# Decoder block on one core: layer norm statistics from a row total and ScalarE squares, tanh gates, a joined first transfer and new instruction lists

### What does this kernel compute?

```python
x = _layernorm(x + attn(x, Wq, Wk, Wv, Wo, Wg1, Wg2, norm_weight))
x = _layernorm(x + xattn(x, token_ids, ctx, ctx, ctx))
x = _layernorm(x + ffn(x, conv_w, Wq, Wk, Wv, Wg, router_w, Wout))

# attn: 16 heads of 16; q, k = rope(silu(x @ W)); linear attention with decay, in chunks of 128 rows
gate = x @ Wg1 @ Wg2
o = o * sigmoid(gate)
o = o * rsqrt(mean(o * o, per head) + 1e-6) * norm_weight
return o @ Wo

# xattn: each token goes to one of 4 experts, chosen by its id
y = (silu(x @ Wg[e].T) * (x @ Wu[e].T)) @ Wd[e].T

# ffn: a step of convolution over 4 positions, then attention over these 4 with a two-way router,
#      a norm per head, a silu gate, and a projection
out = (silu(g) * headnorm(o)) @ Wout
```

### What does the change do?

- Layer norm: the residual addition on VectorE also returns the row total; ScalarE squares `total - 256 * x` and returns its row sum, which is 256^3 times the variance. `bn_stats` and `bn_aggr` go.
- The third residual is added by VectorE out of PSUM; the identity product goes. The last scaling reads SBUF in place of PSUM.
- The gate is `1 + tanh(gate / 2)`, twice the sigmoid; the epsilon of the head norm is multiplied by 4.
- The first tile of x and the query weights come in one transfer; four products of zeros run ahead of it.
- All lists of steps and `BANKS` are new. On VectorE, the marking of the experts is now first; the rank product has left the PSUM banks that the first scores take.

```diff
-            def ln_stats(n, i, xin):
-                eng.wait_ge(S_(f"ln{n}_sum"), i + 1)
-                eng.bn_stats(stats[:, n, i, :], xin).then_inc(S_(f"ln{n}_bn"), 1)
-                eng.wait_ge(S_(f"ln{n}_bn"), i + 1)
-                eng.bn_aggr(agg[:, n, i, :], stats[:, n, i, :]).then_inc(S_(f"ln{n}_stats"), 1)
+            def add_rows(n, i, out, a, b):
+                eng.scalar_tensor_tensor(out=out, in0=a, scalar=1.0, in1=b, op0=ALU.mult, op1=ALU.add,
+                                         accum_out=total[:, n, i:i + 1]).then_inc(S_(f"ln{n}_sum"), 1)

             def residual1(i):
-                eng.tensor_tensor(x1[:, i, :], place("wo", i)[:, 0:D], x_sb[:, i, :], ALU.add)\
-                   .then_inc(S_("ln0_sum"), 1)
-                ln_stats(0, i, x1[:, i, :])
+                add_rows(0, i, x1[:, i, :], place("wo", i)[:, 0:D], x_sb[:, i, :])

+            def spread_of(n, i):          # ScalarE
+                eng.wait_ge(S_(f"ln{n}_sum"), i + 1)
+                eng.activation(h1[:, i, :], x1[:, i, :], ACT.Square, scale=-float(D), bias=total[:, n, i:i + 1],
+                               accum_out=spread[:, n, i:i + 1]).then_inc(S_(f"ln{n}_spread"), 1)

             def ln_root(n, i):            # GpSimd
-                eng.wait_ge(S_(f"ln{n}_stats"), i + 1)
-                eng.tensor_scalar(rstd[:, n, i:i + 1], agg[:, n, i, 1:2], LN_EPS, None, ALU.add)\
+                eng.wait_ge(S_(f"ln{n}_spread"), i + 1)
+                eng.tensor_scalar(rstd[:, n, i:i + 1], spread[:, n, i:i + 1], SPREAD, LN_EPS, ALU.mult, ALU.add)\
                    .then_inc(S_(f"ln{n}_rstd"), 1)

             def stats3(g):                # VectorE
-                    eng.bn_stats(stats[:, 2, i, :], place("fout", g)[:, (l - l0) * D:(l - l0 + 1) * D])\
-                       .then_inc(S_("ln2_bn"), 1)
-                    eng.wait_ge(S_("ln2_bn"), i + 1)
-                    eng.bn_aggr(agg[:, 2, i, :], stats[:, 2, i, :]).then_inc(S_("ln2_stats"), 1)
+                    add_rows(2, i, y[:, i, :], place("fout", g)[:, (l - l0) * D:(l - l0 + 1) * D], h2[:, i, :])

             def project_out(g):           # TensorE
-                    eng.matmul(dst, ident, h2[:, L * c + l, :], start=True, stop=False)
                     for k in range(KT):
                         last = eng.matmul(dst, fT[...], f_out[:, k, :],
-                                          start=False, stop=(k == 1))
+                                          start=(k == 0), stop=(k == 1))

-            def sigmoid_gate(c):
-                eng.activation(gate[...], place("gate", c)[:, :, 0:D], ACT.Sigmoid)
+            def tanh_gate(c):
+                eng.activation(gate[...], place("gate", c)[:, :, 0:D], ACT.Tanh, scale=0.5)

             def gate_o(i):
-                eng.tensor_tensor(og[:, i, :], place("back", i)[:, 0:D], gate[:, i, :], ALU.mult)\
+                eng.scalar_tensor_tensor(out=og[:, i, :], in0=gate[:, i, :], scalar=1.0, in1=place("back", i)[:, 0:D],
+                                         op0=ALU.add, op1=ALU.mult)\

             def load_first_tile():
-                eng.dma_start(xT[:, 0, :, :], two(xt_d[:, 0:KT * P])).then_inc(S_("xT_in0"), 16)
-                eng.dma_start(wts[:, W_Q:W_K], w_d[:, W_Q:W_K]).then_inc(S_("wq_in"), 16)
+                eng.dma_start(wts[:, W_X:W_K], w_d[:, W_X:W_K]).then_inc(S_("first_in"), 16)

             def proj_qk(i):
                 if i == 0:
-                    eng.wait_ge(S_("wq_in"), 16)
-                    project(dst[:, 0:D], xT[:, 0, :, :], w_q)
+                    eng.wait_ge(S_("zeros"), 1)
+                    for _ in range(WARM):     # WARM = 4
+                        eng.matmul(dst[:, 0:D], zeros[:, 0:P], zeros[:, :], start=True, stop=True)
+                    eng.wait_ge(S_("first_in"), 16)
+                    project(dst[:, 0:D], turned_x(0), w_q)
...
             # VectorE's list
-            rope_cos(0)
             mark_experts()
+            rope_cos(0)
+            rope_cos(1)
             rope_add(0)
-            rope_cos(1)
+            place_tokens()
             rope_add(1)
...
             # TensorE's list, its end
-            sum_pairs(0)
             project_b(7)
-            sum_pairs(1)
-            sum_pairs(2)
-            sum_pairs(3)
-            sum_pairs(4)
             transpose_f(0)
             transpose_f(1)
             project_out(0)
+            sum_pairs(2)
+            project_out(1)
+            sum_pairs(3)
+            sum_pairs(4)
             transpose_f(2)
-            project_out(1)
             project_out(2)
             transpose_f(3)
             transpose_f(4)
```

More of the change, by code:

```diff
@@ L24 @@
 LN_EPS, RMS_EPS = 1e-5, 1e-6
+SPREAD = 1.0 / D ** 3
 C_ROPE = 0
@@ L39 @@
 C_END = C_TRIL + L * L * H
-W_Q, W_K = 0, KT * D
-W_V = 2 * KT * D
+W_X = 0
+W_Q = W_X + KT * P
+W_K = W_Q + KT * D
+W_V = W_K + KT * D
 W_G1 = W_V + KT * D
@@ L58 @@
 SLOTS = 7
+WARM = 4
 ITEMS = [(0, 1), (1, 3), (3, 5), (5, 7)]
@@ L103 @@
 BANKS = [
[L104 to L127, removed]
+    [("qk", 1), ("gate", 0), ("scores", 0), ("turn", 3), ("scores", 2), ("scores", 4), ("onT", 0), ("gate", 1),
+     ("state", 3), ("onT", 3), ("att", 5), ("scores", 7), ("att", 7), ("onT", 4), ("xsT", 1), ("down", 0),
+     ("h2T", 0), ("fvk", 3), ("fT", 1), ("sums", 3)],
@@ new lines @@
+    [("gate", 0), ("scores", 0), ("state", 0), ("att", 0), ("scores", 2), ("v", 3), ("qk", 7), ("scores", 4),
+     ("back", 3), ("gate", 1), ("turn", 6), ("back", 4), ("scores", 7), ("xsT", 2), ("up", 2), ("down", 4),
+     ("down", 6), ("h2T", 1), ("fvk", 1), ("sums", 1), ("fout", 3)],
+    [("gate", 0), ("scores", 0), ("qk", 6), ("scores", 2), ("turn", 4), ("scores", 4), ("gate", 1), ("wo", 1),
+     ("wo", 2), ("scores", 7), ("back", 6), ("onT", 5), ("wo", 5), ("onT", 6), ("up", 1), ("xsT", 4), ("h2T", 4),
+     ("h2T", 6), ("fproj", 6), ("fout", 4)],
@@ new lines @@
+    [("qk", 3), ("gate", 0), ("turn", 0), ("scores", 0), ("scores", 2), ("back", 1), ("scores", 4), ("gate", 1),
+     ("onT", 2), ("wo", 3), ("scores", 7), ("wo", 6), ("up", 0), ("up", 3), ("down", 3), ("xsT", 7), ("up", 7),
+     ("fproj", 1), ("fproj", 5), ("fT", 2), ("fout", 2)],
+    [("qk", 0), ("v", 0), ("turn", 1), ("scores", 1), ("state", 1), ("scores", 3), ("att", 3), ("scores", 5),
+     ("scores", 6), ("turn", 7), ("xsT", 0), ("wo", 7), ("xsT", 3), ("up", 4), ("h2T", 3), ("h2T", 5), ("fvk", 7),
+     ("sums", 2)],
@@ new lines @@
+    [("low", 0), ("qk", 4), ("scores", 1), ("back", 0), ("att", 1), ("scores", 3), ("turn", 5), ("att", 4),
+     ("wo", 0), ("scores", 5), ("scores", 6), ("back", 5), ("v", 7), ("wo", 4), ("down", 2), ("up", 5),
+     ("down", 7), ("fvk", 0), ("fproj", 2), ("fvk", 4), ("h2T", 7), ("fproj", 7), ("fvk", 6), ("fout", 1), ("fT", 3)],
+    [("v", 1), ("turn", 2), ("scores", 1), ("low", 1), ("scores", 3), ("v", 4), ("v", 5), ("state", 2),
+     ("scores", 5), ("scores", 6), ("v", 6), ("att", 6), ("xsT", 6), ("up", 6), ("h2T", 2), ("fvk", 2),
+     ("sums", 0), ("sums", 4), ("fT", 4)],
@@ L128 @@
+    [("qk", 2), ("rank", 0), ("qk", 5), ("v", 2), ("scores", 1), ("scores", 3), ("att", 2), ("back", 2),
+     ("onT", 1), ("scores", 5), ("scores", 6), ("back", 7), ("onT", 7), ("down", 1), ("xsT", 5), ("down", 5),
+     ("fproj", 0), ("fproj", 3), ("fproj", 4), ("fvk", 5), ("fT", 0), ("fout", 0)],
 ]
@@ L319, in freed @@
             if kind == "fout":
-                return [normed(2, j) for j in range(finished(i) - GROUPS[i][2] + GROUPS[i][1], finished(i))] + \
-                    [("ln2_bn", finished(i))]
+                return [("ln2_sum", finished(i))]
             if kind == "h2T":
@@ L416, in _ @@
             load_tokens_of(0)
-            load_tokens_of(1)
             load_values_weights()
-            load_output_weights()
             load_constants()
             load_ffn()
+            load_tokens_of(1)
+            clear_sorted(0)
+            load_rows(1)
             choose(0, 0)
-            choose(0, 2)
             clear_sorted(1)
[L425 to L431, removed]
-            load_rows(0)
[L433 to L438, removed]
+            load_rows(0)
             choose(0, 1)
             fetch(0, 1)
-            choose(1, 2)
+            choose(0, 3)
+            fetch(0, 3)
+            choose(1, 0)
+            choose(0, 2)
+            fetch(0, 0)
+            choose(1, 2)
+            load_output_weights()
+            load_slots(0, 0)
+            load_slots(0, 1)
+            load_slots(0, 2)
+            load_slots(0, 3)
+            choose(1, 1)
+            fetch(0, 2)
             fetch(1, 0)
@@ L518, in ln_shift @@
                 eng.wait_ge(S_(f"ln{n}_rstd"), 2 * i + 2)
-                eng.tensor_scalar(shift[:, n, i:i + 1], agg[:, n, i, 0:1], rstd[:, n, i:i + 1], -1.0,
+                eng.tensor_scalar(shift[:, n, i:i + 1], total[:, n, i:i + 1], rstd[:, n, i:i + 1], -1.0 / D,
                                   ALU.mult, ALU.mult).then_inc(S_(f"ln{n}_shift"), 1)
```

(261 more changed lines are left out.)

224 lines of the change are left out of this document (106 added, 118 removed).

### What did one profiled run look like?

How to read it: one execution, slowest core, us unless ns; L and a number is a source line. 1 busy time by engine, 2 the same in 40 slices (tenths; PEclk the granted TensorE clock), 3 DMA queues, 4 the chain that set the end, 5 groups by cost and what they waited for, 6 DMA issues and landing times. The chain is left out here.

```text
span 171.9 us, 3508 instructions
## 1 busy us (share of the span) xinstructions
PE 142.7 (83%) x1172; PEld 110.6 (64%) x1172; DVE 122.3 (71%) x311; ACT 79.0 (46%) x178; POOL 90.3 (53%) x160
## 2 busy tenths in 40 slices
PE   0698938997799798979999799899899982589980
PEld 0554525885666576859998699576766871368860
DVE  0059986797799998988644035648999999986451
ACT  2023652349475256443525674683686421305071
POOL 5545996002107598725760067548866820472763
PEclk9999987999999999999999999999999999659999
DMA  4990005589000001137294953323000000000024
GB/s 118 387 432 13 0 0 181 175 239 366 30 6 0 0 2 34 65 122 243 79 308 147 322 190 123 113 73 93 0 0 4 2 0 0 0 0 0 2 90 154
DMA packets 11490, 17.67 MB, mean 103 GB/s; under 512 B 1233, under 2 KB 8017, under 8 KB 11345
## 3 DMA queue, kind: packets, MB, share of 16 engines
q1 hardware_dynamic: 10272, 14.97, 25.6%
q0 software_dynamic: 768, 2.10, 3.8%
q10 hardware_dynamic: 432, 0.39, 0.9%
HBM read 11.69 MB, written 5.77 MB: 102 GB/s over the span
## 5 line engine op out<-in xcount | busy, mean ns | idle before, releaser
L497 POOL TENSOR_TENSOR early<-early 128x256 f32<-128x256 f32 x16 | 13.7, 878 | 18.5 <-ACT early L741 16.7
L1525 PE MATMUL psum<-wts,uT 128*128 128x400 f32 (+2 forms) x72 | 20.5, 425 | 1.0 <-ACT uT L855 0.6
L1140 DVE TENSOR_TENSOR early<-psum,con 128x1024 f32<-128x1024 f32 x16 | 18.7, 1216 | 2.0 <-PE psum L1588 1.6
L1727 PE MATMUL psum<-early,con 128*128 128x256 f32 x40 | 12.2, 459 | 6.7 <-POOL early L601 4.5
L1525 PE MATMUL psum<-wts,early 128*128 128x256 f32 x40 | 12.0, 441 | 6.0 <-DMA wts<-weights 6.0
L1525 PEld LDWEIGHTS psum<-wts,uT 128*128 128x128 f32 x72 | 12.5, 190 | 6.6 <-issue 2.2
L554 POOL DMA_INDIRECT og<-ys_d,pos x8 | 8.0, 998 | 13.8 <-DMA ys_d<-ys 12.0
L1727 PEld LDWEIGHTS psum<-early,con 128*128 128x128 f32 x40 | 8.7, 229 | 9.6 <-issue 8.3
L1212 DVE TENSOR_TENSOR aT<-zsil,psum 128x512 f32<-128x512 f32 (+1 forms) x8 | 5.0, 619 | 13.8 <-ACT zsil L831 9.3
L1121 DVE TENSOR_TENSOR early<-early 128x512 f32<-128x512 f32 x8 | 6.5, 809 | 11.1 <-ACT early L741 11.1
L1588 PE MATMUL psum<-early 32*128 32x128 f32 x256 | 10.2, 300 | 4.9 <-DVE pos L1096 3.0
(11 more groups left out here) (161 smaller groups left out, 370.1 us busy)
## 6 DMA issues: line engine op xcount, KB each, us to landing
xs_d<-zeros SPq DMA_DIRECT2D x2, 896.0 KB, 5.9
slot_w<-experts SPq DMA_DIRECT2D x7, 256.0 KB, 3.8
xs<-xs_d SPq DMA_DIRECT2D x6, 256.0 KB, 3.4
ys_d<-ys SPq DMA_DIRECT2D x6, 256.0 KB, 2.9
wts<-weights SPq DMA_DIRECT2D x1, 1426.0 KB, 9.4
x_sb<-x_rows SPq DMA_DIRECT2D x2, 512.0 KB, 7.0
x_sb<-experts SPq DMA_DIRECT2D x4, 256.0 KB, 3.2
out<-x SPq DMA_DIRECT2D x8, 128.0 KB, 1.8
```

The lines of the kernel that those rows point to most:

```text
L497: eng.tensor_tensor(dst[:, :, s, :], src[:, :, 1 - s, :], tab[:, :, s, :], ALU.mult)\
L1140: eng.tensor_tensor(probs[:, i % 2, 2 * half:2 * half + 2, :, :, :].rearrange("p g f m n -> p (g f m) n"), place("scores", i)[:, 2 * half: ...
L1525: last = eng.matmul(dst, lhsT[:, k, :], w[:, k, :], start=(k == 0), stop=(k == KT - 1))
L1727: last = eng.matmul(dst[:, (l - l0) * D:(l - l0 + 1) * D], ident, fpv[:, c, a:a + D], start=(m == 0), stop=(m == l))
```

### How long did it take before?

| what | value |
|---|---|
| median of three runs | 174.02 us (172.39 to 174.63) |
| the profiled execution, its own time | 173.68 us |
| its span in the trace | 171.9 us |
| busy: PE, DVE, ACT, POOL | 142.7, 122.3, 79.0, 90.3 us |
| DVE busy in 0 to 10 us and 10 to 20 us | 0.00 and 9.15 us |
| PE busy and granted clock in 20 to 30 us | 6.34 us, 0.83 |
| PE and DVE busy in 80 to 90 us | 10.00 and 6.14 us |
| PE and DVE busy in 120 to 130 us | 9.30 and 9.66 us |
| PE and DVE busy in 140 to 150 us | 4.79 and 9.62 us, granted clock 0.88 |
| PE, DVE, ACT, POOL busy in 160 to 172 us | 7.05, 4.00, 4.06, 7.25 us |

### What was predicted before the run?

The prediction took no single engine as the bound: transfers and VectorE, then TensorE, VectorE's waits, and TensorE and GpSimd at the end. Its terms, 3 + 1 + 2.4 + 2.6 + 1 - 2 = 8 us, gave 166 us, between 160 and 172.

### Did it help?

Change in run time: -10.0%.

The changed kernel takes 156.32 us (median of ten runs, 155.98 to 156.53) against 173.96 us before: a ratio of 0.900 with a 95% interval of 0.897 to 0.902, or 17.6 us less. The profiled execution took 156.23 us, its span is 154.4 us. Ratios and intervals compare only each kernel's fast runs, those within 1.5% of its quickest, while medians are over all its runs.

A forecast was written before the change was run, and what follows sets the result against it.

The forecast's parts named there:

- The start: First scores wait 3.0 us for token placing; marking moved into VectorE's idle time and a changed bank were counted at 3 us.
- The end: Output projection: six identity products of 0.43 us leave the chain, 2.6 us; earlier first-half sums and projections, 1 us more.
- The statistics: Norms shed VectorE work, mostly not time saved; four second residuals in VectorE's chain were worth 4 x 0.61 = 2.4 us.
- the given-back part: 24 squares on ScalarE, near 10 us, and a last norm whose shift VectorE waits for: 2 us lost.
- the prediction's way to the other side: Squares wait behind ScalarE's copies, norms start later, new lists block one another: near 178 us; slower by over 2%: 0.09.
- The tanh gate: Tanh shares ScalarE's table with silu, so four loads of 1.28 us go; ScalarE mostly off the path, counted 1 us.

### Why the prediction had the direction right and half of the size

The main cause of the 17.6 us is the order of the work, with the PSUM banks that go with it. The new lists and banks with all the old operations took 163.25 us, 10.75 us less than the kernel before: in the traces 7.3 us up to the last product of attention and 5.0 us behind the last sum of weighted values, less 1.4 us lost between. The new operations in these lists bring the other 6.9 us; in the old lists, with the squares at places chosen for that run, they made the kernel 12.5 us slower. The forecast was 166 us, with 160 as the lowest bound; the kernel takes 156.3 us. The direction was right, but the two terms for the new order were far too small: 3 us at the start and 1 us at the end, where the new lists alone gained 7.3 and 5.0 us.

- **The start, counted at 3 us: the step that failed most.** The prediction took the new order for one repaired wait, the 3.0 us in which the first scores stood behind the placing of the tokens. With that part alone in the old lists, the last product of attention started only 1.9 us earlier in the one trace taken, and the time, 173.05 against 173.29 us, does not resolve a gain: the wait was gone, but VectorE then waited 2.7 us for GpSimd, and TensorE 1.3 and 1.5 us a little later. The whole set of new lists brought that product 7.3 us earlier, with no operation changed. Ahead of it TensorE's idle time fell from 14.0 to 7.4 us, 0.75 us of this ahead of its first product, which starts at 5.24 instead of 5.99 us; its busy time for the same 732 products fell from 59.9 to 59.2 us. The wait that the profile named was the longest of many behind the first products; the term to be sized was all of TensorE's idle time in the stage.
- **The clock, not counted at all.** Before, after an idle stretch (0.00 us busy from 22 to 24 us), the granted clock fell to 0.66 and then 0.50 up to 28 us; again it stood at 0.50 from 148 to 154 us, behind a stretch with no product from 144 to 146 us. The 0.50 is TensorE's lower level of 1.2 GHz in place of 2.4 GHz. Five stretches of the kernel before (stretch, length, busy us of PE, PEld, DVE, ACT, POOL, granted clock, DMA share, GB/s):

```profile
22.00:24.00 2.00, 0.00 (x0) 0.00 (x0) 1.83 (x6) 1.71 (x3) 1.92 (x4) 1.00 0.00 0
24.00:26.00 2.00, 1.40 (x25) 1.43 (x29) 1.50 (x5) 0.00 (x0) 2.00 (x3) 0.66 0.00 0
26.00:28.00 2.00, 1.54 (x23) 0.82 (x16) 1.25 (x2) 0.40 (x1) 1.75 (x4) 0.50 0.10 32
...
144.00:146.00 2.00, 0.00 (x0) 0.00 (x0) 2.00 (x6) 0.38 (x1) 0.22 (x1) 1.00 0.00 0
...
148.00:150.00 2.00, 1.51 (x4) 0.67 (x2) 1.75 (x8) 0.00 (x0) 0.00 (x0) 0.50 0.00 0
```

After, the clock stands at 1.00 in every stretch up to 150 us. In the changed kernel with the old order at its end, fourteen sums took 4.21 us behind such an idle stretch, at 0.50 to 1.00, and the same fourteen products of the first half 3.04 us without one. So an idle TensorE costs more than its wait; how much of the 17.6 us is the clock's was not separated. The Trainium skill, "TensorE: Matmul & The Clock Gate", section "HAM oscillation — how this bites in real kernels", tells of a kernel whose waits for transfers between bursts of products throttle the clock, so that the next burst starts cold. The trace agrees, with 0.50 behind the idle stretches, here in waits for other engines.

- **The end, counted at 2.6 us for six identity products and 1 us for the order.** The order was the larger: with the old order at the end alone put back, the kernel took 161.6 us, about 5.3 us more, and the new lists alone, which keep all identity products, leave two of the six pairs on the chain of waits. For the removed identity product as such no gain was seen: with bn_stats on VectorE, the kernel that keeps it is 1.4 us shorter behind attention than the one with the residual on VectorE, in one trace of each; with the squares it was not run. A row on the chain of waits was taken for a saving of its own length, but the order took most of these rows off the chain, and the addition came back on VectorE (busy 9.44 us from 140 to 150 us with bn_stats, 6.00 us with the squares).
- **The statistics, counted at 2.4 us less 2 us given back.** With bn_stats and bn_aggr put back for all three norms, and the third residual left on VectorE, the kernel took 161.87 us, 5.55 us more. The mechanism was right, VectorE being short and ScalarE having room, but the size was off: of the 5.9 us by which the span grew, 2.8 us lie behind the last sum, where the prediction counted the identity products and the order of TensorE's work, and nothing for the statistics. The price of a square was also too low: 0.50 + 0.19 us measured, with the read of the row sum, for an estimated 0.43 us. With the new operations in the old lists the given-back part was real and large: GpSimd waited 24 us in all for squares that stood behind other steps, and the kernel took 186.46 us, past the 178 us of the prediction's way to the other side.
- **The tanh gate, counted at 1 us: right.** With the sigmoid alone put back the kernel took 157.6 us, 1.3 us more, for the four table loads of 1.283 us that the prediction named. The Trainium skill, "ScalarE: Activation LUTs", section "What ACT_TABLE_LOAD costs", gives about 1283 ns for a load and a drain on top, 2.66 us in all; the loads here agree with the 1283 ns, and the drain is not told apart in these traces. Exposed in full, the four loads would have cost 5.1 us; 1.3 us is what came through. Two more loads of the kernel before went with the new order.
- **The joined transfer and the zeros products** were not counted. They are worth about 1 us: the start of the last product of attention moved by 3.6 us between the new lists alone and the changed kernel, of which the sigmoid has 1.2 and bn_stats 1.5 us, which leaves 0.9 us if the parts add; and the first eight products end at 7.85 us instead of 8.99 us. They were not run alone, and their shares stay open. It also stays open which of the moved steps in attention carry the 7.3 us, beyond the 1.9 us seen with the experts marked first.

### What carries over to other kernels?

Where a diff replaces the lists of all engines, size it stage by stage, by the idle time of the engine that the stage should keep full, and not by the one wait that the profile names; then add what the clock lost after each idle stretch. An operation moved to another engine is worth what that engine has room for at that place in its list: the same operations gained 6.9 us in one order and cost 12.5 us in another, where the squares stood late. Independent work that stands behind a wait at the end, such as the first half's output here, is best put into the wait.

### What did the runs show of the hardware?

- The first eight products took 3.75 us in the kernel with the new lists and the old operations (5.24 to 8.99 us). In the changed kernel, where products of zeros run first, they took 1.13 us for each four, 2.26 us for eight, and the eight records of zeros products 3.46 us. The granted clock stands at 1.00 for all these stretches, so this difference is not in that column.
- An accumulating operation leaves a second instruction in the trace: 0.190 us on ScalarE and 0.082 us on VectorE for 128 rows.
- A square with a constant scale, a bias for each row and a row sum took 0.501 us for 128 x 256 numbers, against 0.427 us for the plain square of the head norm before; which of the three costs the difference is not told apart.
